# Two layers on one Trainium2 core: routing ahead of the scans, draws by halves, gate weights and norm moments taken in layer 0

## The diff under test

**`hadamard_w2`.** Two butterfly levels instead of four. The other two are done by PE: each of a piece's four outputs is a sum of eight matmuls (rounded part and rest of four groups), with +H or -H (`had_minus`). The buffers of both parts hold eight groups instead of two.

**`layer0`.** In batch 1, in every fourth step, one of 16 pieces of Wf, Wc, Wr and Wo is loaded by SP, split by ACT and POOL one step later (Wo scaled by POOL first), and stored by SP (512 KB) a step after that. In the boundary steps DVE takes mean and variance of each finished tile, and SP stores them.

**`tail`.** The raw weights and the statistics are gone; the split weights and the moments are loaded. Rows of the first three batches are copied in float32 (`plain`), and their logits are four plain float32 products with the raw router weights for each half. The last batch is as before. The draws have two passes: 16 `early` rounds over the first 1024 columns, when the keys of batches 0 and 1 exist, whose 128 tokens take the last places of those columns; then 16 rounds over these 128 and the second 1024 columns. The mask and the gate product go to POOL. Scans begin when no routing operation is left, and while routing is unfinished the stream stops at `("due", 0, 0)`, behind the turns of batch 1. The rest of `zsplit` goes from POOL to DVE, an add to the output has four tiles instead of two, and DVE starts at most about 1.6 us of scan operations ahead of an expert's product.

The diff, cut to its core:

```diff
-    LEVELS = int(math.log2(NC))
+    LEVELS = int(math.log2(CB))
...
+                    for g in range(NB):
+                        pe.wait_ge(s_lo, q * NB + g + 1)
+                        h = h_n if bin(k & g).count("1") % 2 else h_r
+                        n = (q * NB + g) % (2 * NB)
+                        pe.matmul(ps[:, i % 2, :], h[:, :], hi[:, n, :], start=(g == 0), stop=False)
+                        ins = pe.matmul(ps[:, i % 2, :], h[:, :], lo[:, n, :], start=False, stop=(g == NB - 1))
...
+        def later_piece(b, i, at):
+            return i // 4 if b == 1 and 0 <= i < STEPS and i % 4 == at else None
...
+                    if b is not None and 0 <= i - STEPS - 1 < NT:
+                        t = i - STEPS - 1
+                        dve.wait_ge(s_gbfree, gb["W", b, STEPS + t] + 1)
...
+                        dve.bn_stats(stats2[:, :], Y[:, t, :]).then_inc(s_bn2, 1)
+                        dve.wait_ge(s_bn2, b * NT + t + 1)
+                        dve.bn_aggr(mv2[:, t, :], stats2[:, :]).then_inc(s_ag2, 1)
...
+                for r in range(6 * (b - 1), min(6 * b, ROUNDS)) if b else ():
+                    yield ("early", r), 2.6
...
             for r in range(ROUNDS):
-                yield ("draw", r), 4.9 if r + 1 < ROUNDS else 2.4
+                yield ("draw", r), 3.0 if r + 1 < ROUNDS else 1.5
+                if r == 3:
+                    yield ("topsum",), 2.4
+                    yield ("den",), 0.8
...
+                if o == 1:
+                    yield ("due", 0, 0), 0
+                    yield ("gap",), 8.0
...
-                        if t % 2:
-                            yield ("yadd", o - 1, t // 2), 0
+                        if t % 4 == 3:
+                            yield ("yadd", o - 1, t // 4), 0
...
+                    if todo[0][0][0] == "due" and todo[0][0][1:] not in done and route:
+                        break
...
-                room = (6.2 if e is not None else 0.0 if spent else 3.0) + spent - dve
+                room = min(room, 1.0) + (min(spent + 6.2 - dve, 5.0) if e is not None else (spent if spent else 3.0) - dve)
...
-                        if ok and (turn % 3 == 0 or not scans):
+                        if ok:
...
-                    if scans and not (took and room <= 0):
+                    if scans and scans[0][0:2] in gates_at and not took and (started is not None or not route):
...
+                        w, rest_ = drawn[:, 8 * r:8 * r + 8], slice(T // 4 - CAP, T // 2)
...
+                        dve.max(w, key[r % 2][:, rest_]).then_inc(s_drawn, 1)
...
-                    ahead = len(scans) // 3 if e is not None else 0
+                    ahead, cost = 0, 0.0
+                    while e is not None and ahead < len(scans) and cost < 1.6:
+                        cost += scan_cost(scans[ahead][2])
+                        ahead += 1
...
+                        if v[0] == "zsplit":
+                            o, t = v[1:]
+                            dve.wait_ge(s_zh, o * NT + t + 1)
+                            dve.tensor_tensor(Z[:, t % 2, 1], gated_tile(t), Z[:, t % 2, 0].bitcast(F32), ALU.subtract)\
+                               .then_inc(s_zl, 1)
...
+                        if b < batches - 1:
+                            pe.wait_ge(s_tth, tt["head", b, 4 * h + 3] + 1)
+                            for k in range(KT):
+                                ins = pe.matmul(RT[:, :], xn[:, 0, k * P:(k + 1) * P], plain[:, k, h * D:(h + 1) * D],
+                                                start=(k == 0), stop=(k == KT - 1))
```

More of the change, by code:

```diff
@@ L132, in _ @@
                         if q:
-                            low((q - 1) * NB + level)
+                            for k in range(NB // LEVELS):
+                                low((q - 1) * NB + level * (NB // LEVELS) + k)
                 for k in range(NB):
@@ L267, in layer0 @@
         s_sq, s_red, s_ms, s_oroot, s_on = (sem("z_" + n) for n in ("squares", "sq_sum", "mean_sq", "out_root", "normed"))
+        s_rsc, s_rin, s_rh, s_rl, s_rst, s_rmul = (sem("z_rec_" + n) for n in ("scale", "in", "high", "low", "stored", "scaled"))
+        s_bn2, s_ag2, s_mvst = sem("z_bn2"), sem("z_bn2_joined"), sem("z_mv_stored")
         s_y = [sem(f"z_y{t}") for t in range(NT)]
@@ L1255, in schedule @@
                     items.append(v)
-                    if v[0] in ("head", "turn"):
+                    if v[0] in ("turn", "zsplit") or v[0] == "head" and v[1] == batches - 1:
                         dve += 0.75
-                    if v[0] == "head" and v[2] >= 4:
-                        dve += 0.75
-                    if v[0] == "logit" and v[2] == 0:
-                        dve += 5.0
                     if v[0] == "cols":
-                        cols_at[v[1]] = s
+                        cols_at[v[1]] = s + 1
+                        later.append((s + 1, ("keep", v[1])))
                     if v[0] == "proj" and v[2] == 0 and v[3] % 2 and v[4]:
-                        later.append((s, ("gates", v[1], v[3] // 2)))
+                        gates.append((v[1], v[3] // 2))
                     if v[0] == "proj" and v[2] == 1 and v[3] % 2 and v[4]:
@@ L1298, in schedule @@
                                 later.append((s + 1, ("exp",)))
-                            if k == "gate":
+                            if k == "zsum":
+                                later.append((s + 1, ("mask",)))
+                            if k == "den":
                                 later.append((s + 1, ("gatestore",)))
@@ L1327, in tail @@
         plan = schedule()
[L1329 removed]
+        tt, low, pp, link = {}, {}, {}, {}
         for e, items, _, _ in plan:
@@ L1335, in tail @@
                     tt[v] = len(tt)
+                    if v[0] == "turn" or v[1] == batches - 1:
+                        low[v] = len(low)
                 if v[0] in ("proj", "outp"):
@@ L1659, in route @@
                         dve.tensor_scalar(slots[:, :], tmp[:, :], float(T), None, ALU.add).then_inc(s_slot, 1)
-                for t in range(NT):
-                    statistics(0, t)
-                join_statistics(0)
-                dve.wait_ge(s_c, 64)
+                dve.wait_ge(s_mv_in, 16)
+                dve.tensor_scalar(rstd[:, :, :], mv[:, :, :, 1], LN_EPS, None, ALU.add).then_inc(s_var, 1)
+                dve.tensor_scalar(shift[:, :, :], mv[:, :, :, 0], -1.0, None, ALU.mult).then_inc(s_var, 1)
+                dve.wait_ge(s_c, 48)
                 dve.wait_ge(s_set, 3)
@@ L1680, in _ @@
                     for v in items:
[L1681 to L1689 removed]
+                        if v[0] == "head" and v[1] == batches - 1:
+                            low_rows(v, v[2])
+                        if v[0] == "keep":
+                            b = v[1]
+                            dve.wait_ge(s_co, b + 1)
+                            dve.tensor_copy(L[:, b * NT:(b + 1) * NT, :], CO[:, :].rearrange("p (t e) -> p t e", e=E)).then_inc(s_lg, 1)
                         if v[0] == "turn":
@@ L1759, in scatter @@
                                             compute_op=ALU.add).then_inc(s_chain, 16)
-                head_root(0)
+                for b in range(batches):
+                    head_root(b)
                 opened = False
@@ L1959, in rows_low @@
                     last = ("turn", o, 4 * h + 3) if o else ("head", batches - 1, 4 * h + 3)
-                    pe.wait_ge(s_ttl, tt[last] + 1)
+                    pe.wait_ge(s_ttl, low[last] + 1)
                 def item(v, turned):
@@ L2031, in item @@
                             ins = three_products(pe, dst, [Z[:, t % 2, part, k, :] for part in range(2)],
-                                                 [W_o[:, part, k * D:(k + 1) * D] for part in range(2)], k == 0, k == KT - 1)
+                                                 [W_o[:, k, part, :] for part in range(2)], k == 0, k == KT - 1)
                         ins.then_inc(s_ppf, 1)
```

384 lines of the change are left out of this document (185 added, 199 removed).

## The computation

```python
# layer 0
xn = layernorm(x)                                  # mean and variance over 512
attn = softmax(q1 k1) - softmax(q2 k2) * lmbda     # 8 heads, causal, 1024 x 1024
hidden = fwht(silu(xn @ W1.T) * (xn @ W3.T))       # Walsh-Hadamard over 2048
x = x + attention_out + hidden @ W2.T
# layer 1, "recurrent" half
xn = layernorm(x)
r, f, c = silu(xn @ Wr), sigmoid(xn @ Wf), silu(xn @ Wc)
_, h = associative_scan(lambda a, b: (a.f * b.f, b.f * a.c + (1 - b.f) * b.c), (f, c), axis=1)
y = r * rmsnorm(h, ln_scale) @ Wo
# layer 1, expert half: 64 experts, top 8 of them for each token, 128 places each
logits = xn @ router_w.T
topk_w, topk_idx = top_k(softmax(logits), 8);  topk_w /= topk_w.sum()
# the first 128 tokens that chose an expert, in order, are its rows
hmid = silu(xb @ w_gate) * (xb @ w_up)
out[token] += topk_w * (hmid @ w_down)
x = x + y + out
```

## The kernel as it stood

| what | value |
|---|---|
| median of 3 runs | 3558.89 us (3558.53 to 3561.99) |
| the profiled execution's own time | 3558.2 us |
| its span in the profile | 3556.4 us |
| PE busy | 3152.5 us (89%) |
| DVE busy | 1874.8 us (53%) |
| POOL busy | 1657.9 us (47%) |
| ACT busy | 1258.9 us (35%) |
| DMA moved | 420.67 MB, 118 GB/s |

### One profiled run, no edit

The page is one execution under the profiler, slowest core; times in us unless marked ns, Lnnn a source line. Parts: engine busy times, 40 slices in busy tenths (PEclk is TensorE's granted clock), DMA queues, the critical chain, the costliest instruction groups (busy, mean ns, idle before and its releaser), DMA issues. The chain is left out here.

```text
span 3556.4 us, 45391 instructions
## 1 busy us (share of the span) xinstructions
PE 3152.5 (89%) x16145; PEld 2457.8 (69%) x16145; DVE 1874.8 (53%) x3938; ACT 1258.9 (35%) x2814; POOL 1657.9 (47%) x1444
## 2 busy tenths in 40 slices
PE   2999999899999989999999999998582699898986
PEld 0777777777777868777777877877372566566654
DVE  6555555645565564555565565565569713333130
ACT  2344444333344333443342443433431122222222
POOL 3366657624464543545453354455321343443543
PEclk9999999999999999999999999999686799999998
DMA  5533223441122242221224221120741386776776
GB/s 160 185 113 104 101 88 109 133 149 66 65 73 83 92 128 95 78 89 55 71 98 151 83 78 66 60 72 30 273 145 62 99 220 177 178 218 166 196 189 131
DMA packets 212381, 420.67 MB, mean 118 GB/s; under 512 B 21056, under 2 KB 95424, under 8 KB 209600
## 3 DMA queue, kind: packets, MB, share of 16 engines
q1 hardware_dynamic: 193472, 373.73, 31.2%
q0 software_dynamic: 18688, 44.05, 6.8%
HBM read 309.09 MB, written 108.56 MB: 117 GB/s over the span
## 5 line engine op out<-in xcount | busy, mean ns | idle before, releaser
L728 POOL TENSOR_SCALAR probs<-probs,comb 128x512 f32<-128x512 f32 (+3 forms) x384 | 222.8, 589 | 1041.2 <-DVE comb L685 1041.0
L840 ACT ACTIVATE probs<-score_ps,neg_max 128x640 f32<-128x640 f32 (+7 forms) x512 | 374.8, 738 | 481.9 <-DVE neg_max L691 481.9
L691 DVE TENSOR_REDUCE neg_max<-score_ps 128x2 f32<-128x256 f32 (+7 forms) x256 | 347.3, 1357 | 115.9 <-PE score_ps L962 115.5
L733 POOL TENSOR_TENSOR probs<-probs 128x512 f32<-128x512 f32 (+3 forms) x384 | 384.7, 1017 | 10.7
L737 POOL TENSOR_TENSOR out_root<-out_root,neg_half 128x16 f32<-128x16 f32 x128 | 372.9, 2914 | 5.3 <-DVE out_root L668 5.3
L763 ACT ACTIVATE attT<-turn_ps 128x512 fp32r<-128x512 f32 (+3 forms) x384 | 189.3, 493 | 471.8 <-PE turn_ps L871 469.0
L593 DVE TENSOR_TENSOR layer_sum<-product_ps,layer_sum 128x512 f32<-128x512 f32 x384 | 263.0, 685 | 36.3 <-PE product_ps L40 30.8
L959 PE MATMUL score_ps<-keys_all,queries_all 64*128 64x512 f32 (+3 forms) x2304 | 276.4, 363 | 0.0
L580 DVE TENSOR_TENSOR attT<-turn_ps,attT 128x512 fp32r<-128x512 f32 (+3 forms) x384 | 212.9, 554 | 110.1 <-ACT attT L763 107.4
L638 DVE SCALAR_TENSOR_TENSOR hidden<-gate_tanh,product_ps 128x512 f32<-128x512 f32 x128 | 88.1, 688 | 298.6 <-ACT gate_tanh L805 298.6
L959 PEld LDWEIGHTS score_ps<-keys_all,queries_all 64*128 64x128 f32 x2304 | 186.2, 185 | 67.1 <-issue 30.7
(11 more groups left out here) (241 smaller groups left out, 7404.1 us busy)
## 6 DMA issues: line engine op xcount, KB each, us to landing
w_qk<-weights_split SPq DMA_DIRECT2D x48, 512.0 KB, 4.4
w_gate<-weights_split SPq DMA_DIRECT2D x48, 512.0 KB, 3.3
w_up<-weights_split SPq DMA_DIRECT2D x48, 512.0 KB, 3.5
w_down<-weights_split SPq DMA_DIRECT2D x48, 512.0 KB, 6.2
e_gate_up<-in_w_gate_dram SPq DMA_DIRECT2D x64, 384.0 KB, 3.9
e_gate_up<-in_w_up_dram SPq DMA_DIRECT2D x64, 384.0 KB, 5.1
e_down<-in_w_down_dram SPq DMA_DIRECT2D x64, 384.0 KB, 4.6
values_by_head<-hidden_split SPq DMA_DIRECT2D x32, 512.0 KB, 3.3
```

The source lines that it names most:

```text
L691: dve.tensor_reduce(nmax[:, i % 2, :], score_tile(i % NT), AX.X, ALU.max, negate=True)\
L728: pool.tensor_scalar(PR[:, r, 1, c], PR[:, r, 1, c], comb[:, i % 4:i % 4 + 1], 1.0, ALU.mult, ALU.mult)\
L733: pool.tensor_tensor(PR[:, r, 0, c], PR[:, r, 0, c], PR[:, r, 1, c], ALU.add).then_inc(s_comb, 1)
L840: act.activation(PR[:, i % 2, q, 0:(j + 1) * P], score_tile(j)[:, q, :], ACT.Exp, bias=nmax[:, i % 2, q:q + 1], accum_out=sums[:, i % 16, ...
```

## Forecast, written ahead of the run

VectorE was taken to bound W2's preparation and the routing, TensorE most of the rest. Terms -16.4 + 2.5 + 3 + 0.4 - 42.3 - 26 = -78.8 from 3558.2 gave 3479.4, so 3480, range 3440 to 3535.

## On the chip

Faster: a run takes 2.8% less time than it did.

The changed kernel takes 3463.65 us (median of four runs, 3456.27 to 3467.01) against 3560.44 for the kernel before: ratio 0.9722, 95% interval 0.9699 to 0.9744. The forecast was 3480 in a range of 3440 to 3535, 79 us saved; 97 were saved. The profiled execution is the fastest of the four (3456.27 us, span 3454.1, against 3556.4 before), so its stages are read with the spread of the other runs beside them.

What follows compares the result with a forecast made beforehand.

Steps and rivals of the forecast that it cites:

- 0.14 us a piece: Layer 0, batch 1: each of 16 gate-weight pieces costs 0.14 us, taken from batches 0 and 1 before; +2.5 us.
- The moments (+3): Layer 0's boundary steps: statistics of finished tiles mostly hide in VectorE's idle time; +3 us, upper bound 23.
- 0.7 us a batch: Head stage: plain float32 logit products take 3.4 us instead of 2.8 for each of three batches, +0.7 us a batch.
- rival on the draws: Routing: two passes of draws gain nothing; if early rounds find no gap, 41 us come back: 3521, chance 0.05.
- the cover: Routing: 16 early and four late rounds fit VectorE's idle time in head and projection stages; without it early rounds cost 41 us.
- -20: Expert phase: gain from moving zsplit's low part to VectorE, against 36.7 us of projections' waits for GpSimd; -20 us.
- -7: Expert phase: fewer holes raise TensorE's clock and win back a sixth of 43 us lost; -7 us.
- -15: Expert phase: capping scans ahead of an expert's product at 1.6 us cuts the hidden turn's 23.2 us wait for VectorE; -15 us.
- -8: End of the expert phase: eight adds of four tiles for sixteen of two shorten the chain that ends last; -8 us.
- the 32 that were forecast as work brought in: Expert phase: projections, output product and sums moved in (+26), plus a gap and scan burst (4); +32 us.
- bound of -61: Expert phase: lower bound of the -26 us term, if all waits go and none of the burst is paid.
- The slower rival: Expert phase: VectorE's 32 low parts wait for ScalarE and delay hidden transposes; 2.5 us a tile reaches 3558; chance 0.08.

Runs made afterwards that it cites:

- experts first: The changed kernel with a planner that never forces scans ahead of an expert, so experts begin when their slots exist: 3455.93 us, ratio 0.9691.

## Review

### Why the prediction held, point by point

The total is right, the shares less so. In the profiles layer 0 cost 7 us more than forecast, and the head stage and the expert phase gave 11 and 21 more; that these misses partly cancel is luck.

*Preparation*: right, 15.4 of 16.4 us, and taking it back alone costs 18 us of the total. VectorE's butterflies end near 36 us, as worked out, and TensorE's spacing fell to 0.23, the work in long runs. The Trainium skill (TensorE: Matmul & The Clock Gate, Part 1) has activity release the clock; the trace agrees: 0.43 us apart up to 25.7 us, 0.23 after that. The slow start was not absorbed by later waits, since there are none: twelve products of the unbroken run at 0.43 us cost 2.4 us (12 x 0.2).

*Layer 0*: the step "0.14 us a piece" failed; the term was 2.5 us, and batch 1 grew by 9 to 13. It averaged over pieces that need nothing but a copy and a subtraction, and those indeed cost nothing here; a W_o piece puts a GpSimd operation ahead of ScalarE's, and a wait in one engine's order goes on to the next. Four pieces cost 9.4 of the 12.7 us of the profile, 2.3 us each; the other 3.3 are two stretches of half clock that the kernel before has in another batch. The moments (+3) cost nothing to be seen: from the first to the last of the eight stores of a boundary it takes at most 0.7 us longer than before.

*Head stage*: 8.5 us forecast, 19.4 in this profile, but it took 71 to 83 us from normalisation to projections in profiles of kernels that run the same or nearly the same stage. Windows of 20 us of it, and a group of four transposes in each, in the changed kernel and in that with adds of two tiles, which has the same code there:

```profile
2540.73:2560.73 20.00, 14.84 (x70) 8.24 (x71) 5.34 (x28) 13.03 (x22) 0.00 (x0) 1.00 0.87 304
...
2543.90 0.66 PE L1973 MATMUL rows_ps<-t_ident,forget 128*128 128x128 f32 x4 [0.53 <-ACT forget L1852]
```

```profile
2536.48:2556.48 20.00, 16.98 (x60) 9.98 (x60) 5.34 (x28) 11.11 (x18) 0.00 (x0) 0.74 0.80 279
...
2540.95 1.12 PE L1973 MATMUL rows_ps<-t_ident,forget 128*128 128x128 f32 x4 [0.21 <-ACT forget L1852]
```

The clock is 1.00 against 0.74, the same transposes take 0.66 against 1.12 us, and ScalarE, which goes on without a wait in the first until its last tile (0.26 us), waits for them in the second (0.80 and 0.59 us). 74.0 us in the first profile and 82.9 in the other are 18 and 9 less than the 91.95 before; the forecast's 84.9 (4 x 20.2 + 3 x 0.7 + 2) was at the cautious end. The plain products, which the forecast took to cost 0.7 us a batch, neither cost nor win anything to be seen. What is left as the cause are the statistics and splits that left the stage; these were not put back alone.

*Routing*: right to 1 us at the first gather, and the slots came 132 us after the first projection, as worked out; only GpSimd's gate products took longer than forecast. But it was not for the reason that stands first in the change: the two passes win 1.4 us. What the prediction's rival on the draws said is so in another way; the cover holds, but it would hold long rounds too. What makes the 33 us is the order. Behind the projections and ahead of the first gather VectorE had 53.2 us of draws and 49.4 of scans before; it has 31.9 and 30.6 now, and 36.2 and 30.7 with one pass of draws. Before, scans took VectorE's time under the projections and between the draws (17.4 us of them in one place of the earlier trace rows), so fewer rounds were done early, and nearly a whole group of scans more stood ahead of the first gather. This is read from the three traces; the old order was not put back alone.

*Expert phase*: the first half of the mechanism was right, the second not shown. Taking the low part of the gated tiles back costs 53 us of the phase, so the term "-20" for it, with "-7" for the clock, was too small: TensorE does the 131 products more, which the forecast priced at 26 us, with 4 us more of busy time, so the higher clock gave back some 22 (an estimate from these numbers). The "-15" for the cap is 8 to 11, and not by the wait that it named; that wait is gone all the same. The "-8" of the adds measured 7 to 10, in front of the last product and not behind it. Taken back one at a time, the three undo 68 to 74 of the 79 us that are made up of 47 gained and the 32 that were forecast as work brought in. (The bound of -61 does not follow from the terms: with all waits gone and the burst unpaid they give -55. Nothing else rests on it.)

*The slower rival* asked for 2.5 us a tile; VectorE waited 65 us for 20 tiles, 3.3 us each, so the waits came as it said. TensorE waited 2.1 us for the gated tiles and 1.7 for the hidden product, so hardly any of it went on.

### What to carry to other kernels

Work moved off an engine is worth what stands in that engine's queue ahead of it, not its own length: 32 operations of 1.3 us were worth 53 us of the expert phase, because they stood behind transfers. A split of work over two engines that each wait for the other in a fixed order should be priced by the queues of both. And before believing in a faster form of a step, take it back alone: two of the edits here, the two passes of draws and the plain products, win nothing that can be told in the total. And follow a gain to the end of its stage: most of the 7 us that batch 1 won with W_o's scaling on ScalarE was gone at the end of layer 0.

### What was not expected of the hardware

The granted clock of the same head stage differed between profiles (1.00 or 0.74 over the same 20 us), which moves the stage by 9 us. Whether it is also the spread of the changed kernel's four runs, 3456 to 3467 us, is not shown, since only the fastest of them was profiled. Short stretches of half clock in layer 0, 1.6 us each, stood at the same few places of a batch and moved from batch to batch with edits elsewhere. GpSimd's eight gate products took 3.75 us while VectorE ran short merge rounds, 5.47 while it began a scan, and 9.16 with experts first, where the scan ran beside all of them; VectorE's first step of that scan, 1024 columns wide, took 2.97 us there, and 1.22 at its start in the changed kernel.
